# Expert results stored four tiles at a time instead of two, with the stores written out one by one

## The edit

The eight result buffers form two groups of four instead of four pairs. A store moves four tiles, 256 KB; the last one of the first stage moves the two tiles that remain. ScalarE waits for a free group before every fourth tile. SyncE's loop over rings of eight tiles is replaced by 18 and 47 stores written out, each with its address fixed.

```diff
-                self.res2 = [wide[:, o - 256 * n:o - 256 * n + 256].rearrange("p (o d) -> p o d", o=2) for n in range(RING // 2, 0, -1)]
+                self.res4 = [wide[:, o - 512 * n:o - 512 * n + 512].rearrange("p (o d) -> p o d", o=4) for n in range(RING // 4, 0, -1)]
...
-            pairs = results[c.n][:, :].rearrange("(n o p) d -> n p o d", p=128, o=2)
-            def tiles(first_tile, count):
-                for u in range(1, count, 2):
-                    sp.wait_ge(S(p + "res_ready"), first_tile + (u + 3))
-                    sp.dma_start(pairs[bass.ds(first_tile // 2 + u // 2, 1)].rearrange("n p o d -> p (n o) d"),
-                                 ring.res2[u // 2]).then_inc(S(p + f"res_st{u - 1}"), 16)
-            with sp.Fori(0, c.tiles // RING) as i:
-                tiles(i * RING, RING)
-            rest = c.tiles % RING
-            tiles(c.tiles - rest, rest)
-
-            for u in range(0, RING, 2):
-                sp.wait_ge(S(p + f"res_st{u}"), 16 * (c.tiles // RING + (u < rest) + 1))
+            tiles = results[c.n][:, :].rearrange("(n p) d -> n p d", p=128)
+            stores = -(-c.tiles // 4)
+            for n in range(stores):
+                lo, hi = 4 * n, min(4 * n + 4, c.tiles)
+                sp.wait_ge(S(p + "res_ready"), hi + 2)
+                sp.dma_start(tiles[lo:hi].rearrange("n p d -> p n d"),
+                             ring.res4[n % 2][:, 0:hi - lo, :]).then_inc(S(p + f"res_st{n % 2 * 4}"), 16)
+
+            for n in range(2):
+                sp.wait_ge(S(p + f"res_st{4 * n}"), 16 * ((stores + 1 - n) // 2 + 1))
...
-            for u in range(0, RING, 2):
+            for u in range(0, RING, 4):
                 act.sem_inc(S(p + f"res_st{u}"), 16)
...
-                    if u % 2 == 0:
+                    if u % 4 == 0:
                         act.wait_ge(S(p + f"res_st{u}"), first_tile * (16 // RING) + 16)
                     s.copy(ring.res[u], ps[:, 6 + u % 2, 0:D]).then_inc(S(p + "res_ready"), 1)
```

## The program it belongs to

```python
# first expert layer: 8 experts, 2 picked, hidden width 512
def body(acc, params):
    W1e, b1e, W2e, b2e, cwe = params
    h = jax.nn.relu(xf @ W1e + b1e)
    y = h @ W2e + b2e
    return (acc + cwe[:, None] * y, None)
...
# second expert layer: 8 groups of 8 experts, 2 x 2 picked, hidden width 256
h = jax.nn.relu(jnp.einsum('td,gedh->tgeh', xt, W1) + b1)
y = jnp.einsum('tgeh,gehd->tged', h, W2) + b2
group_out = jnp.einsum('tged,tge->tgd', y, c2)
out = jnp.einsum('tgd,tg->td', group_out, c1)
```

## Where the time went without the edit

| | before |
|---|---|
| median of 3 runs | 1260.01 us (1259.58 to 1261.12) |
| profiled execution | 1253.56 us, span 1247.2 us |
| TensorE / VectorE / ScalarE / GpSimd busy | 735.2 / 751.3 / 406.4 / 533.7 us |
| stores of results (L455) | 129, 128.0 KB each |
| HBM read / written | 76.08 MB / 31.38 MB |

### Profiler output for the unedited kernel

The page is one execution under the profiler, slowest core; times in us unless marked ns, Lnnn a source line. Parts: engine busy times, 40 slices in busy tenths (PEclk is TensorE's granted clock), DMA queues, the critical chain, the costliest instruction groups (busy, mean ns, idle before and its releaser), DMA issues.

```text
span 1247.2 us, 17208 instructions
## 1 busy us (share of the span) xinstructions
PE 735.2 (59%) x4620; PEld 581.7 (47%) x4620; DVE 751.3 (60%) x2157; ACT 406.4 (33%) x1123; POOL 533.7 (43%) x562
## 2 busy tenths in 40 slices
PE   0205966769999237877687412567777799520000
PEld 0205355559999214434255301367776699510000
DVE  6896175856665318888776799745554555633322
ACT  2274151524444233443102405623333366200000
POOL 8853000245450545564100004756666500477774
PEclk9998985559999656676665755589999999755555
DMA  2390049202221266757500404123333222122221
GB/s 68 110 393 1 1 133 307 108 24 68 71 68 46 57 118 128 145 116 141 101 0 1 130 0 120 35 76 85 83 87 86 81 65 64 50 69 61 69 61 52
DMA packets 107842, 108.46 MB, mean 87 GB/s; under 512 B 15875, under 2 KB 94274, under 8 KB 107522
## 3 DMA queue, kind: packets, MB, share of 16 engines
q1 hardware_dynamic: 94524, 80.48, 24.0%
q0 software_dynamic: 13248, 27.06, 8.6%
HBM read 76.08 MB, written 31.38 MB: 86 GB/s over the span
## 4 chain that ended last, share of the span: by engine, by line
PE 47%; DVE 25%; issue 8%; POOL 7%; ACT 7%; DMA 3%; another core or an unknown queue 2%; SPq 1%; DVEq 0%; ACTq 0%; POOLq 0%
PE ps L566 14%; PE ps L573 12%; POOL wide L816 7%; DVE wide L1203 6%; PE ps L1769 4%; DVE bnst L870 2%; PE ps L561 2%; PE ps L1939 2%; ACT wide L1567 2%; DVE h L1182 2%; ACT wide L1630 2%; PE ps L2029 1%; PE ps L1980 1%; ACT wide L1632 1%
## 5 line engine op out<-in xcount | busy, mean ns | idle before, releaser
L816 POOL DMA_INDIRECT wide<-results,place x192 | 185.4, 965 | 177.4 <-SPq L468 112.0
L795 POOL DMA_INDIRECT wide<-xrows,holder x188 | 180.2, 959 | 139.6 <-PE ps L561 81.7
L573 PE MATMUL ps<-big,wide 128*128 x1312 | 195.8, 281 | 34.8 <-ACT wide L533 24.6
L566 PE MATMUL ps<-wide 128*128 (+1 forms) x1324 | 204.8, 287 | 10.7 <-DVE wide L481 8.2
L573 PEld LDWEIGHTS ps<-big,wide 128*128 128x128 f32 x1312 | 170.3, 195 | 39.8 <-issue 39.6
L566 PEld LDWEIGHTS ps<-wide 128*128 128x128 f32 x1324 | 172.9, 196 | 23.1 <-issue 20.7
L486 DVE TENSOR_SCALAR wide<-ps,wide 128x128 f32<-128x128 f32 x331 | 109.2, 348 | 122.7 <-PE ps L566 103.7
L533 ACT ACTIVATE wide<-ps,wide 128x128 f32<-128x128 f32 x331 | 114.1, 366 | 186.5 <-PE ps L566 147.7
L1203 DVE TENSOR_REDUCE wide<-ps 125x3 f32<-125x1500 f32 (+1 forms) x96 | 143.8, 1541 | 46.7 <-PE ps L1769 45.5
L1769 PE MATMUL ps<-big 97*125 97x500 bf16 x256 | 105.7, 549 | 39.4 <-DVE wide L1203 31.4
L1182 DVE SCALAR_TENSOR_TENSOR h<-wide,gate,h 125x128 f32<-125x128 f32 x152 | 52.2, 352 | 122.7 <-DMA wide<-results,place 90.3
(11 more groups left out here) (353 smaller groups left out, 1097.7 us busy)
## 6 DMA issues: line engine op xcount, KB each, us to landing
results<-wide SPq DMA_DIRECT2D x129, 128.0 KB
big<-kappa SPq DMA_DIRECT2D x8, 1750.0 KB, 20.8
big<-parts SPq DMA_DIRECT2D x96, 125.0 KB
big<-in_L_ffn_W_dram SPq DMA_DIRECT2D x10, 1024.0 KB, 9.4
big<-in_L_ffn_W_dram SPq DMA_DIRECT2D x64, 128.0 KB, 2.8
parts<-wide SPq DMA_DIRECT2D x24, 250.0 KB
xrows<-wide SPq DMA_DIRECT2D x2, 1792.0 KB
wide<-results,place POOLq DMA_INDIRECT x192
```

Of the source, the lines that this page charges most:

```text
L566: last = t.matmul(ps[:, (2 if k < c.HC // 2 else 4) + u % 2, 128 * k:128 * k + 128], ring.w1[u % U][:, 128 * k:128 * k + 128], turned, sta ...
L573: last = t.matmul(ps[:, 6 + u % 2, 0:D], ring.hid[u % 2][:, 128 * k:128 * k + 128], w[:, D * k:D * k + D], start=k == 0, stop=k == c.HC - 1)
L795: gp.indirect_dma_start(ring.rows[j % RING], None, xrows[:, :], bass.IndirectOffsetOnAxis(ap=holder[:, j:j + 1], axis=0)).then_inc(S(q + f ...
L816: gp.indirect_dma_start(got[n % 8], None, results[f][:, :], bass.IndirectOffsetOnAxis(ap=place[f][:, k, t:t + 1], axis=0)).then_inc(S(f"go ...
```

## Expected

The prediction took the tile loop of the two expert stages, with TensorE busiest, as the bound. Removed waits, landing time and the later last store summed to 0, a microsecond either way: 1259.8 us, range 1255.5 to 1265.

## On the chip

About level: a run takes 0.28% more time than it did.

| | before | after |
|---|---|---|
| device time, median (39 executions each, same chips) | 1258.66 us (1254.76 to 1262.35) | 1262.42 us (1256.87 to 1267.43) |
| ratio | | 1.0028, 95% interval 1.0018 to 1.0038 |
| profiled execution | 1253.56 us, span 1247.2 us | 1260.33 us, span 1257.1 us |
| stores of results | 129, 128.0 KB each | 64, 256.0 KB each (the one of 128 KB is not listed apart) |

A forecast was written before the change was run, and what follows sets the result against it.

The forecast's parts named there:

- the last store's 0.5 us: End of second stage: last store and first gathers come 0.5 us later, hidden since VectorE combines nothing until 13 us after.
- no change as the likeliest case: Whole kernel: time within 0.2% of before, given a chance of 0.53.
- a case that was given a chance of 0.25: Whole kernel: slower by over 0.2%, chance 0.25; faster by over 0.2% had 0.22.
- Half of ScalarE's waits for free buffers and half of the stores go: Expert tile loops: 64 of 129 stores, half of ScalarE's buffer waits and SyncE's loop go; none shows as a wait.
- a limit of 4.2 us: Second stage's loop: buffers are rewritten 4.2 us after a store's issue, before 6.0; a 256 KB store needs 2.6 us.
- The rival: Second stage: stores take 4.4 us under gathers, ScalarE waits 0.2 us per group of 47, about 1269 us; no separate chance.
- a microsecond either way: Stores among row gathers and other traffic: how 256 KB bursts fall adds or saves a microsecond, sign left open.

## Review

### Why the prediction was wrong: the last store's 0.5 us does not stay hidden, and a longer burst lengthens TensorE's register loads

The prediction was 1259.8 us, with no change as the likeliest case; the kernel took 1262.42 us against 1258.66, a ratio of 1.0028 (1.0018 to 1.0038). The time lies in the range that was given, but the kernel is slower by a little more than 0.2%, a case that was given a chance of 0.25.

**The main cause of the 3.8 us is the size of the second stage's last store.** As one transfer of 256 KB it makes the final stage's gathers start 2.60 us after the last copy instead of 2.14. With that the last batches' bias products, which TensorE makes beside the gathers, miss the moment at which VectorE needs them. With this one store halved and everything else left as changed, the kernel took 1.001 (0.9995 to 1.0026) of the time before instead of 1.0028: 2.3 us of the 3.8 were gone, between intervals that overlap slightly. The reverse, the kernel before with only its last store doubled, also took 1.001 (0.9994 to 1.0026), so the time alone does not settle the size. In the trace the effect is plain in both directions. First to last gather took 172.16 us with the change, 163.39 us with the last store halved, 162.78 us before, and 173.52 us in the kernel before with only its last store doubled. Without the bias work it took 162.53 us with pairs and 162.92 us with fours.

The single executions agree. In the traces, an execution that took only 1.7 to 3.2 us longer than its profiled span is one with a late bias. Of 96 executions with a small last store none took less than 5.2 us longer. Of the changed kernel's 41 executions 28 took at most 2.0 us longer. Those 28 averaged 1263.1 us and the other 13 averaged 1259.8; 28/41 of that difference is 2.2 us, close to the 2.3 that halving the store gave. The record does not tell the chips of these 41 apart, so part of the difference may be the chips'. Where both kernels were traced on one and the same chip, nearly all of the cost lies behind the last copy: from there to the end the changed kernel took 191.3 us and the kernel before 184.2, 7.1 us more, and the two executions differ by 6.9 us.

**What is left, 1.3 to 1.8 us, goes with the 256 KB stores of the tile loop**, and it is not clear of noise: 1.3 us with the last store halved, and 1.8 us for fours (stores of four tiles) against pairs (of two) without the bias work. The trace shows one place where fours lose: 60 tiles near the end of the second stage took 3.4 us longer, as told below. It also shows that on one and the same chip fours gained a little more in the stage's first 120 tiles (192.07 against 195.92 us, and without the bias work 189.70 against 193.38). The whole stage, first to last copy, then took 264.53 us with fours against 265.02 with pairs, and 261.80 against 262.43; only in the first two traces were pairs ahead, 260.60 against 261.69 us. Why the first 120 tiles go faster, and where the 1.3 to 1.8 us lie, stays open.

Point by point:

- *Half of ScalarE's waits for free buffers and half of the stores go, and that frees no time.* Right. ScalarE's copies waited 31.1 us for TensorE in the stage after the change, 26.7 us before, and never for a store.
- *A 256 KB store lands in about 2.6 us against a limit of 4.2 us, so the loop does not wait for buffers.* Right, and the size too: 2.60 us from the end of the last copy to the first gather, against 2.14 us for 128 KB. The rival, a 256 KB store that takes 4.4 us to land and a kernel of 1269 us, did not show. The Trainium skill, in "DMA: Bandwidth & Descriptors", section "Anatomy of one DMA — SWDGE (gpsimd) path", fits GpSimd's transfers with 2.0 us plus the bytes at 436 GB/s. An estimate by that page is 2.3 and 2.6 us for the two sizes; the 2.14 and 2.60 us here have a steeper slope, 0.46 us for 128 KB instead of 0.3.
- *The last store's 0.5 us is hidden, because VectorE combines nothing until 13 us after the first gather.* This is the step that failed. It looked at the first consumer of the gathers. It did not follow the second chain into those sums, TensorE's turn, ScalarE's copy, TensorE's product, VectorE's addition, whose deadline lies near the end. The copies of that chain, once per batch, show it. Kernel before (start, duration, engine, operation, idle time and releaser):

```profile
1092.61 0.57 ACT L1558 COPY cst<-ps 64x500 f32<-64x500 f32 x1 [3.13 <-PE ps L2029]
1096.95 0.57 ACT L1558 COPY cst<-ps 64x500 f32<-64x500 f32 x1 [3.77 <-issue]
1122.93 0.57 ACT L1558 COPY cst<-ps 64x500 f32<-64x500 f32 x1 [25.41 <-remote]
1156.56 0.57 ACT L1558 COPY cst<-ps 64x500 f32<-64x500 f32 x1 [33.06 <-remote]
```

Kernel after:

```profile
1094.12 0.57 ACT L1555 COPY cst<-ps 64x500 f32<-64x500 f32 x1 [3.13 <-issue]
1098.51 0.57 ACT L1555 COPY cst<-ps 64x500 f32<-64x500 f32 x1 [3.82 <-PE ps L2019]
1117.49 0.57 ACT L1555 COPY cst<-ps 64x500 f32<-64x500 f32 x1 [18.41 <-remote]
1151.09 0.57 ACT L1555 COPY cst<-ps 64x500 f32<-64x500 f32 x1 [33.03 <-remote]
1184.69 0.57 ACT L1555 COPY cst<-ps 64x500 f32<-64x500 f32 x1 [33.03 <-remote]
```

  The first batches follow each other at 3.7 us. Then the chain falls into steps of 33.6 us, while the gathers need only some 20 us a batch. In the kernel before three copies come after such an idle time, the last at 1190.16; its product is signalled at 1212.53, 7 us before VectorE uses it at 1219.57. In the kernel after there are four, the last at 1218.29; its product is signalled at 1239.27, and VectorE waits 14.29 us. One more slow step uses up the reserve. TensorE itself works 3 us per batch; what is late is its signals. In these stretches GpSimd issues a gather every 1.25 us, and the recorded signals of TensorE come 11.2 and 22.4 us apart. In the last tiles of the loop, when no gathers are issued, they lag by 0.01 us. The gathers alone do not explain it: the products of the first batches, the one that ends at 1091.60 in the kernel before for instance, were signalled within 0.02 us while gathers were issued already. Why the later ones are late, and why a start of 0.5 us later brings the first late one a batch earlier, stays open. What differs at the start is how the gathers meet VectorE's large operations. The second and third gathers (L816, start and duration) of the kernel before:

```profile
1073.14 1.02 POOL L816 DMA_INDIRECT wide<-results,place  x1 [0.30 <-issue]
1074.47 2.02 POOL L816 DMA_INDIRECT wide<-results,place  x1 [0.30 <-issue]
```

  The same two (L813) of the kernel after:

```profile
1078.96 2.75 POOL L813 DMA_INDIRECT wide<-results,place  x1 [0.30 <-issue]
1082.01 1.90 POOL L813 DMA_INDIRECT wide<-results,place  x1 [0.30 <-issue]
```

  In all five traces with a last store of 256 KB the second gather took 2.74 or 2.75 us (the four with a late bias and the fours without bias work), and in all five with 128 KB it took 1.02 or 1.03 us.
- *How 256 KB bursts fall among other traffic is worth a microsecond either way.* The sign and the place were open in the prediction. In the time it is a cost of 1.3 to 1.8 us, not clear of noise. In the 60 tiles near the end of the stage it is a cost of 3.4 us, and TensorE's sequencer pays it. For every second tile it loads registers from a table in SBUF. Kernel before, the 60 tiles (min/median/max in ns):

```profile
L419 PEldq TENSOR_LOAD <-tile_table x30: 328/335/422, 1000.6 to 1061.1; - x30
```

  Kernel after:

```profile
L419 PEldq TENSOR_LOAD <-tile_table x30: 327/385/796, 1002.5 to 1066.4; - x30
```

  The 30 loads add up to 10.5 us before and 13.9 us after, 3.4 us more, and the 60 tiles took 66.08 us instead of 62.70, 3.4 us more. Pairs written out give the same match below (loads 0.6 us less, tiles 0.6 us less), and fours in a loop above it (3.9 and 3.9 us more). A store's packets run for 0.58 us with 128 KB and 1.03 us with 256 KB. In the kernel after, 14 of the 30 loads fell among a store's packets and took 436 to 796 ns; of the 16 others 15 took 327 to 334 ns. In another trace of the changed kernel a store was issued at 1052.96 and its packets ran from 1053.9 to 1054.9. The load at 1054.09 took 635 ns, the one at 1052.07 without packets 332 ns. With pairs 29 of the 30 loads fell among packets too, but none took more than 422 ns, so it is the length of the burst that counts. Most of the stretched loads ended 0.1 to 0.2 us before the last packet of their burst, in the long bursts as in the short ones. Tiles follow each other at 0.9 to 1.4 us and TensorE has no slack there. The Trainium skill, in "Trainium Architecture — The Big Picture", section "What this means for kernel authors", says that engine work and DMA use separate sides of SBUF and do not contend. For the matmuls that agrees (busy 61.89 and 62.33 us). It does not say on which side a sequencer's register load is; here such loads grow with a store's packets, from some 330 ns to 436 to 796.

**Why 9.4 us of lateness cost only 2 us.** From the first gather of the final stage to the end of the execution the kernel before took 1253.56 - 1071.72 = 181.8 us, the changed one 1260.33 - 1077.40 = 182.9, the one with the last store doubled alone 182.9 and the one with it halved 182.6. This suggests that something that the trace does not show ends about 182 us after the first gather, and hides the first 8 to 10 us of a late bias. It is an inference, and that end is not quite fixed: without the bias work it came after 179.9 and 180.4 us. Where the bias was later still, the time followed: 188.7 us when the changed kernel was run again on another chip (first to last gather 179.58 us, ratio 1.0053), and 189.8 us with fours kept in a loop (180.68 us, ratio 1.0081). What it is that ends at 182 us, and why the bias was later on that chip, stays open.

### What to carry to other kernels

When a change shifts the start of a stage, by half a microsecond even, follow every chain that feeds that stage to its last deadline, not only to its first consumer; a chain with a small reserve near the end is where the shift turns up. Make the last transfer before a barrier small even if the others are large: here it takes one extra store and gave back some 2 us of 3.8, at the edge of the noise. Fewer, larger transfers free nothing where no engine waits for issue or landing, and a sequencer's register load that falls into a longer burst waits longer. And count over all executions what one trace shows: the late bias reached the end of the kernel in 28 of 41 executions with one kernel and in 4 of 12 with another whose traces look alike.

### What the runs showed of the hardware that was not expected

- A register load of TensorE's sequencer from SBUF takes 327 to 335 ns undisturbed and 436 to 796 ns while a 256 KB store's packets run. The Trainium skill, in "DMA: Bandwidth & Descriptors", section "Latency and other measured facts", gives a floor of some 600 ns for a `tensor_load`; the traces here have half of it.
- TensorE's signals arrived up to 30 us late in a stretch in which GpSimd issued indirect gathers back to back every 1.25 us: ScalarE sat idle 33.03 us before a copy of 0.57 us whose input needs 1 us of TensorE. The cause is not shown; at the start of the same stretch the signals came within 0.02 us.
- An execution took 1.7 to 11.3 us longer than the span that the profile shows: 8.6 us in the trace of the kernel with the last store halved, 1.7 us in that of the changed kernel on another chip, and 9.2 to 11.3 us without the bias work. A span is no measure of a few microseconds of time.
